# Attention in a decoder layer: maxima rows and softmax denominators turned by small SBUF transfers, outputs scaled by column behind the output product

## What was changed

The maxima of every head but the first go by a transfer from the 128x4 columns into a row of `qaux`, in the order query by query, tile inside; "sq" reads its queries with that stride. "den" now gives, in four products of 32 partitions each, the denominators of a pair, ScalarE copies 256 columns, and a transfer turns them to 128x8 columns; "rc" is one reciprocal of 128x8. "norm" is gone: "wo" works on the unscaled outputs of each head by itself, and "res" adds them, scaled by column, in eight instructions. The score matrices run one tile further ahead, "den" stands behind the last "pv" of the pair, and the last sum leaves its fourth tile to TensorE. SyncE's queue follows PLAN; the loads of `w1` and `w2` stand behind it.

```
-AHEAD = 2
+AHEAD = 3
 LATE = 2
-M_AT = 3
+ROWS_PE = 1
+LATER_AT = 6
...
         put(v + 1, 0, ("pv", p, 0), ("pv", p, 1))
-        put(v + 1, 2, ("pv", p, 2), ("pv", p, 3))
-        put(v + 1, 3, ("pvout", p))
-        put(v + 2, 0, ("den", p))
-        put(v + 2, 2, ("denout", p))
-        put(v + 2, 3, ("rc", p, 0))
-        if v + 4 < H:
-            for c in range(1, QT):
-                put(v + 3, c - 1, ("rc", p, c))
-            put(v + 3, 3, ("norm", p))
-            put(v + 4, 1, ("wo", p))
-            put(v + 4, 3, ("res", p))
...
+        put(v + 1, 2, ("pv", p, 2), ("pv", p, 3), ("den", p))
+        put(v + 1, 3, ("pvout", p), ("denout", p))
+        put(v + 2, 1, ("wo", p))
+        put(v + 2, 3, ("rc", p), ("res", p))
...
                 plan.append(("sq", taken // QT, taken % QT))
+                if taken % QT == QT - 1:
+                    plan.append(("m", taken // QT))
                 taken += 1
-            if t == M_AT and v + 1 < H:
-                plan.append(("m", v + 1))
...
+            def maximum_row(n):
+
+                sp.wait_ge(a_mx, QT * n + QT)
+                sp.dma_start(qaux[MROW:MROW + 1, n % SLOTS].bitcast(F32).rearrange("o (q t) -> o q t", t=QT),
+                             mneg[:, n % 2].bitcast(F32)).then_inc(a_mdma[n % 2], 16)
...
-            score_operands(0)
-            score_operands(job_of(0, 1))
-            score_operands(job_of(1, 0))
-            sp.dma_start(wos[:], wo_att).then_inc(s_wo, 16)
-            score_operands(job_of(1, 1))
...
+            for e in PLAN:
+                if e[0] == "hi" and JOBS[e[1]][0] == "q":
+                    high_operands(e[1])
+                elif e[0] == "lo" and JOBS[e[1]][0] == "q":
+                    low_operands(e[1])
+                    if e[1] == job_of(1, 0):
+                        sp.dma_start(wos[:], wo_att).then_inc(s_wo, 16)
+                elif e[0] == "m" and e[1] >= ROWS_PE:
+                    maximum_row(e[1])
+                elif e[0] == "denout":
+                    sp.wait_ge(a_dens, e[1] + 1)
+                    sp.dma_start(dcols[:].rearrange("q j t -> q (j t)"),
+                                 dsb[0:P:32, 0:2 * P].rearrange("i (m n) -> i m n", m=32)).then_inc(a_dcols, 16)
...
             sp.wait_ge(a_whi, 2)
             sp.wait_ge(a_wlo, 2)
...
-                    nc.tensor.matmul(MAXB[t % 2][:], qaux[0:MROW, u, t * P:(t + 1) * P], khaux[0:MROW, g],
+                    nc.tensor.matmul(MAXB[t % 2][:], qaux[0:MROW, u].rearrange("k (q t) -> k t q", t=QT)[:, t], khaux[0:MROW, g],
                                      start=True, stop=True).then_inc(a_sq, 1)
...
-                    for j in range(2):
-                        ins = nc.tensor.matmul(mb[HD * j:HD * j + HD, :], ones[:], psums[:, (2 * p + j) % 4], start=True, stop=True)
+                    sums = psums[:, 2 * (p % 2):2 * (p % 2) + 2].rearrange("k j (t q) -> k q j t", t=QT)
+                    for n in range(4):
+                        ins = nc.tensor.matmul(mb[32 * n:32 * n + 32, 0:2 * P], ones[:, 0:32], sums[:, 32 * n:32 * n + 32], start=True, stop=True)
...
-                        mb = take(e)
+                        mb = (ROWB, take(e))
                         for t in range(QT):
-                            ins = nc.tensor.matmul(mb[:, t * P:(t + 1) * P], onorm[:, p % 2, t * P:(t + 1) * P], wos[:, p],
-                                                   start=True, stop=True)
+                            for j in range(2):
+                                rows = slice(HD * j, HD * j + HD)
+                                ins = nc.tensor.matmul(mb[j][:, t * P:(t + 1) * P], otsb[rows, p % 2, t * P:(t + 1) * P], wos[rows, p],
+                                                       start=True, stop=True)
...
+                    nc.vector.reciprocal(rlast[:, k].rearrange("p j t -> p (j t)"), src).then_inc(a_rc, 1)
-                elif kind == "norm":
-                    p = e[1]
-                    dve.wait_ge(a_rc, QT * p + QT)
-                    dve.wait_ge(a_outs, p + 1)
-                    nc.vector.tensor_tensor(onorm[:, p % 2], otsb[:, p % 2], rden[:], ALU.mult).then_inc(a_norm, 1)
...
+                        mb = (ROWB, arrived(("wo", p)))
                         for j in range(2):
+                            for t in range(QT):
+                                if t in written and (j, t) != (0, QT - 1):
+                                    dve.wait_ge(s_own, written[t])
+                                ins = nc.vector.scalar_tensor_tensor(out=xres[:, t], in0=mb[j][:, t * P:(t + 1) * P],
+                                                                     scalar=rlast[:, k, j, t:t + 1], in1=xres[:, t], op0=ALU.mult, op1=ALU.add)
...
-                    for t in range(1, QT):
+                    added = QT - (n == H - 1)
+                    for t in range(1, added):
```

More of the change, by code:

```diff
@@ L135, in attention_plan @@
     put(H - 1, 1, ("pv", p, 2), ("pv", p, 3), ("pvout", p), ("den", p))
[L136 to L138 removed]
+    put(H, 0, ("rc", p), ("wo", p, 0))
+    put(H, 0, ("pv", p + 1, 0), ("pv", p + 1, 1), ("pv", p + 1, 2), ("den", p + 1, 0), ("pv", p + 1, 3), ("den", p + 1, 1), ("wo", p + 1, 0), ("wo", p + 1, 1))
+    put(H, 1, ("res", p, 0), ("pvout", p + 1), ("rc", p + 1), ("res", p + 1, 0), ("res", p + 1, 1))
     for v in range(H + 1):
@@ L315, in decoder_kernel @@
         a_sq, a_mx, a_m, a_mrow = sem("a_sq"), sem("a_mx"), sem("a_m"), sem("a_mrow")
+        a_dcols = sem("a_dcols")
+        a_mdma = [sem(f"a_mdma{n}") for n in range(2)]
         a_st, a_exp, a_psum = sem("a_st"), sem("a_exp"), sem("a_psum")
@@ L341, in early_bank, with column_banks, column_tiles @@
             return STB[turned] if i == 1 else OUTB
+        def column_banks(p, half):
+            return MAXB if p == PAIRS - 2 else (MISC, (OUTB, STB[1]))[half]
+        def column_tiles(p, half):
+            return range(QT) if p == PAIRS - 2 else range(2 * half, 2 * half + 2)
         def score_bank(g, t):
@@ L411, in _ @@
             position_rows(1)
-            score_operands(0)
-            score_operands(job_of(0, 1))
-            score_operands(job_of(1, 0))
-            sp.dma_start(wos[:], wo_att).then_inc(s_wo, 16)
-            score_operands(job_of(1, 1))
[L417 to L424, removed]
+            later = [(lncols, ln_cols), (wproj, w_proj), (splitc, split_cols), (gatew, gate_w), (wmv, w_mv)]
+            later += [(dst, src.partition_broadcast(P)) for dst, src in ((box, bo_x), (gateb, gate_b), (eid, expert_id), (mask8, mask))]
+            for e in PLAN:
[11 more added lines that the diff above has]
+                                 dsb[0:P:32, 0:2 * P].rearrange("i (m n) -> i m n", m=32)).then_inc(a_dcols, 16)
+                elif e in (("st", G - 1, QT - 1), ("st", 2 * G - 1, QT - 1)):
+                    position_rows(e[1] // G + 2)
+                elif e[0] == "st" and e[2] == 1 and LATER_AT <= e[1] < LATER_AT + len(later):
+                    dst, src = later[e[1] - LATER_AT]
+                    sp.dma_start(dst[:], src).then_inc(s_later, 16)
             sp.wait_ge(a_whi, 2)
@@ L523, in attention @@
                         keep_warm(8, STB[1])
-                elif kind == "m":
+                elif kind == "m" and e[1] < ROWS_PE:
                     n = e[1]
@@ L563, in attention @@
                     else:
[L564 to L569, removed]
+                        last, at = p == PAIRS - 1, 2 * QT * (p % 2)
+                        if e[2:] == (1,):
+                            pe.wait_ge(a_exp, LAST_EXP)
+                            for t in range(QT):
+                                ins = nc.tensor.matmul(ROWB[:, at + QT + t:at + QT + t + 1], probs[:, (H - 1) % 4, QT - 1, t * P:(t + 1) * P],
+                                                       ones[:, 0:1], start=False, stop=(t == QT - 1))
+                        else:
+                            pe.wait_ge(a_mrow, ROWS_PE)
+                            if last:
+                                pe.wait_ge(a_rc, PAIRS - 1)
+                            else:
+                                pe.wait_ge(a_mfree[turn(("wo", p - 1))[0]], frees(("wo", p - 1)))
                             for j in range(2):
-                                ins = nc.tensor.matmul(mb[:, 2 * t + j:2 * t + j + 1], psums[:, (2 * p + j) % 4, t * P:(t + 1) * P],
-                                                       ones[:, 0:1], start=True, stop=True)
-                        ins.then_inc(done, 1)
+                                for t in range(QT):
+                                    ins = nc.tensor.matmul(ROWB[:, at + QT * j + t:at + QT * j + t + 1], psums[:, (2 * p + j) % 4, t * P:(t + 1) * P],
+                                                           ones[:, 0:1], start=not last or (t, j) == (0, 0), stop=not last)
+                        ins.then_inc(a_den, 1)
                         return
-                    for j in range(2):
```

(70 more changed lines are left out.)

62 lines of the change are left out of this document (21 added, 41 removed).

## The computation

```
B, L, D = 2, 512, 128;  H, KV, HD = 16, 4, 64
xn = layernorm(x)                                  # x: [B, L, D], float32
q, k, v = xn @ Wq, xn @ Wk, xn @ Wv                # 16 query heads, 4 key/value heads
q, k = rope(q), rope(k)
attn = q @ k.T / sqrt(HD) + slopes[h] * (pos_k - pos_q)
attn = softmax(attn, axis=-1)                      # 16 heads, 512 x 512
x = x + (attn @ v).reshape(B, L, H * HD) @ Wo
...                                                # cross-attention, then the feed-forward block
```

## Baseline

| what | before |
|---|---|
| median of 3 runs | 210.59 us (210.2 to 210.83) |
| the profiled execution's own time | 211.35 us |
| its span, slowest core | 209.5 us (cores: 205.9 to 209.5) |
| PE busy | 193.5 us, 92% |
| DVE busy | 149.6 us, 71% |
| ACT busy | 118.0 us, 56% |
| POOL busy | 103.1 us, 49% |
| landing of a 128 KB transfer within SBUF | 2.3 to 2.4 us |
| landing of `w1` (two of 1,024 KB), of `w2` (2,048 KB) | 9.6 us, 17.2 us |

### Its profile

How to read it: one execution, slowest core, us unless ns; L and a number is a source line. 1 busy time by engine, 2 the same in 40 slices (tenths; PEclk the granted TensorE clock), 3 DMA queues, 4 the chain that set the end, 5 groups by cost and what they waited for, 6 DMA issues and landing times. The chain is left out here.

```text
span 209.5 us, 3514 instructions; the slowest of 8 cores (205.9 to 209.5 us)
## 1 busy us (share of the span) xinstructions
PE 193.5 (92%) x1293; PEld 125.7 (60%) x1293; DVE 149.6 (71%) x272; ACT 118.0 (56%) x208; POOL 103.1 (49%) x86
## 2 busy tenths in 40 slices
PE   7599989999999999999999999997899899987994
PEld 7467768745544546536464455575886444466993
DVE  3369946686989989979979978477967886026324
ACT  2258796897989676696466564441315376850020
POOL 7233566659476785774957654908030970001000
PEclk9958995999999999999999999999999999999999
DMA  5983265525404350510699900000000000000000
GB/s 93 249 222 73 57 150 116 136 61 120 21 0 105 75 125 6 119 31 7 147 239 305 325 38 0 0 3 0 0 3 0 3 0 0 3 0 3 0 2 13
DMA packets 8189, 14.94 MB, mean 71 GB/s; under 512 B 1931, under 2 KB 3083, under 8 KB 8012
## 3 DMA queue, kind: packets, MB, share of 16 engines
q1 hardware_dynamic: 8172, 14.72, 29.3%
HBM read 8.36 MB, written 0.07 MB: 40 GB/s over the span
## 5 line engine op out<-in xcount | busy, mean ns | idle before, releaser
L1185 ACT ACTIVATE probs<-bank 128x512 f32<-128x512 f32 x64 | 38.1, 599 | 21.8 <-PE bank L547 20.9
L906 DVE TENSOR_REDUCE mneg<-bank 128x1 fp32r<-128x512 f32 x64 | 42.2, 673 | 10.9 <-PE bank L518 10.7
L1300 POOL TENSOR_TENSOR psums<-psums,probs 128x512 f32<-128x512 f32 x32 | 43.4, 1358 | 11.5 <-ACT probs L1185 10.1
L546 PE MATMUL bank<-qaux,khaux 97*128 97x512 f32 x64 | 29.9, 467 | 2.0 <-ACT probs L1185 1.2
L554 PE MATMUL bank<-probs,vst 128*64 128x512 f32 x128 | 30.8, 604 | 0.0
L608 PE MATMUL bank<-onesb 128*128 128x128 bf16 x360 | 26.3, 233 | 1.2 <-DVE onesb L816 1.1
L1300 POOL TENSOR_TENSOR psums<-probs 128x512 f32<-128x512 f32 x16 | 20.4, 1276 | 13.2 <-ACT probs L1185 13.2
L518 PE MATMUL bank<-khaux,qaux 96*128 96x512 f32 x64 | 26.5, 422 | 0.4 <-DVE mneg L906 0.3
L547 PE MATMUL bank<-qfull,klohi 128*128 128x512 f32 x64 | 26.0, 406 | 0.0
L608 PEld LDWEIGHTS bank<-onesb 128*128 128x128 bf16 x360 | 23.6, 106 | 3.2 <-DVE onesb L816 1.1
L546 PEld LDWEIGHTS bank<-qaux,khaux 97*128 97x128 f32 x64 | 12.5, 195 | 20.4 <-issue 14.9
(11 more groups left out here) (194 smaller groups left out, 327.8 us busy)
## 6 DMA issues: line engine op xcount, KB each, us to landing
qfull<-qhi SPq DMA_DIRECT2D x16, 128.0 KB, 2.4
qfull<-qlo SPq DMA_DIRECT2D x16, 128.0 KB, 2.4
warena<-in_w SPq DMA_DIRECT2D x2, 1024.0 KB, 9.6
w2s<-in_w SPq DMA_DIRECT2D x1, 2048.0 KB, 17.2
qaux<-qhi SPq DMA_DIRECT2D x15, 128.0 KB, 2.3
cossin<-in_cos_sin SPq DMA_DIRECT2D x1, 512.0 KB, 7.3
warena<-in_rest_w SPq DMA_DIRECT2D x1, 512.0 KB, 9.1
prepw<-in_prep_w SPq DMA_DIRECT2D x1, 512.0 KB, 10.6
```

The lines of the kernel that those rows point to most:

```text
L546: nc.tensor.matmul(STB[t % 2][:], khaux[0:MROW + 1, g, keys], qaux[0:MROW + 1, u], start=True, stop=False)
L906: nc.vector.tensor_reduce(mneg[:, n % 2, t:t + 1], MAXB[t % 2][:], AX.X, ALU.max, negate=True).then_inc(a_mx, 1)
L1185: nc.scalar.activation(probs[:, n % 4, t], STB[t % 2][:], ACT.Exp, scale=HD ** -0.5).then_inc(a_exp, 1)
L1300: ins = nc.gpsimd.tensor_tensor(sums, probs[:, n % 4, 0] if t == 1 else sums, probs[:, n % 4, t], ALU.add)
```

## A guess before measuring

TensorE was taken to bound the attention stage: 4.5 us of turning products plus 5.4 of denominators less 0.9 of output products made 9, less 1 for VectorE's burst and 1 for late weights, 7 us: 203.5 us, 198.5 to 209.

## Measured

The kernel now needs 2.0% more time.

The changed kernel takes 215.06 us (median of 4 runs, 214.32 to 215.59) against 210.71 us for the kernel before: a ratio of 1.0198, 95% interval 1.0147 to 1.0249. It is slower, by about 2%: the interval lies above 1 and on both sides of 1.02. The profiled spans of its eight cores are 210.8 to 213.7 us, where they were 205.9 to 209.5.

The account below looks back on a forecast made before the run.

Parts of the forecast that it names:

- TensorE's records without a gap bound the stage, so each product taken out moves the end: Attention stage: TensorE busy without a gap from 84 to 100 us; only shortening its stream or VectorE's waits moves the end.
- The turning products are worth 0.3 us a head: TensorE's four products a head that turn the maxima: removing them saves 0.3 us for each of 15 heads, 4.5 us.
- The denominators get 0.9 us a pair cheaper: Denominator product in four column groups needs about half of 1.08 us, one fill and drain less: 5.4 us over six pairs.
- Half-depth output products cost 0.15 us a pair: Output product as eight half-depth ones that can run side by side on TensorE: charged 0.15 us a pair, 0.9 us.
- VectorE's burst of eight scaled additions gives back 1 us in all: Eight scaled additions a pair, 2.16 us at a stretch, may hold up a maximum and TensorE: 1 us back.
- Weights behind the last maximum row cost 1 us: Expert weights issued some two heads before the end use up nearly all slack of GpSimd's mask and rstd: 1 us.
- The strongest way to the slower side: Rows stuck in the one sync queue and late weights stop TensorE between heads, halving its clock: 214 us; slower 0.12.

## Afterwards

### Why the prediction was wrong

It forecast 203.5 us, 198.5 to 209; 215.06 us were measured, and the sign was wrong. By its own terms some 7 us should have left the stretch from head 3 to head 13; that stretch grew by 1.39 us. The larger part of the measured growth lies behind it, in the tail (from the last score tile to the first transpose behind the attention), which the forecast priced only by the late weights.

**TensorE's records without a gap bound the stage, so each product taken out moves the end: this step failed.** The records did look full (8.00 of 8 us), but the ends of matmuls are modelled, and starts of products showed gaps around the score products (queries on the partitions) whose maxima VectorE takes. With the maxima rows moved to transfers alone, 3.3 us of turning products left the stretch from head 3 to head 13, and it became 0.86 us shorter: gaps around the score products grew from 1.0 to 3.5 us. With only the output products put back to full depth, their 1.2 us less came back as 1.1 us more of such gaps. Two things make them. One is the round from a score product over its maximum on VectorE and back, with two banks (0.7 us ahead of score products before, 1.0 in the changed kernel, 1.6 with the maxima rows alone); what in VectorE's order delays each maximum was not taken apart. The other was not in the forecast: read in steps of four elements, a score product's stationary operand takes 309 ns to load, not 196, and where the load must wait for a maximum it stands in TensorE's stream (0.3 us in all before, 1.3 changed). That load is told from the trace; no run puts it back alone.

**The turning products are worth 0.3 us a head: right in size.** They took 3.32 us for 11 heads.

**The denominators get 0.9 us a pair cheaper: the largest mis-sized term.** A block with its switch took 1.18 us, where it had taken 1.01. The forecast asked of four column groups of 256 columns half the time of two of 512. The groups did start together, four within 0.05 us, but the next four started 0.51 us later, where two of 512 columns took 0.48. In the inner attention of the same trace four groups of 128 columns follow each other after 0.13 us, and full products of 128 columns after 0.11. So groups do run side by side here. The Trainium skill, page "TensorEngine Tiling (Array Packing)", section "Tiling Modes", says that different tiles can execute in parallel; the trace agrees. What differs in the denominators is that the sums are read in steps of 128 elements, so the order of reading is the likely cause; no run tests it alone.

**Half-depth output products cost 0.15 us a pair: they cost 0.28**, 1.09 us against 0.81, plus a longer switch ahead of them (0.33 us or more, not 0.23). They do run side by side, as forecast: two start every 0.112 us, the step of one product of full depth before. The surplus lies at the two ends of the block.

**VectorE's burst of eight scaled additions gives back 1 us in all: not shown to be the burst.** Between head 3 and head 13 the gaps around the score products grew by 1.95 us; with the maxima rows alone, without the burst, they grew by 2.5. Some 1.0 us in either is the longer weight load.

**Weights behind the last maximum row cost 1 us: not in the changed kernel, but as a floor under it.** There rstd (GpSimd's part of the norm ahead of the next stage) waited for the variances on all eight cores. With the last denominators in one block again the tail got shorter, and on six cores rstd waited for the weights; with the maxima rows alone VectorE lost up to 3.04 us to it, and the kernel took 213.71 us.

**The rest of the tail was left out of the sum, and it is the main cause of the slowdown.** Of the 4.66 us that the mean span grew, 3.31 lie there (12.49 to 15.80 us). Two things add up. The last pair's denominators in two blocks cost 1.1 us: with the weights loaded early, the tail at full clock took 13.64 us with two blocks (on the one core that held it) and 12.53 with one. And TensorE's clock fell from 2.4 to 1.2 GHz (granted 1.00 to 0.50) on all eight cores, behind blocks of 16 one-column products of which the change put a further one ahead of the last score tiles: 15.80 - 13.64 is 2.2 us on the mean of this execution. With the same products 128 columns wide no core fell to half and the tail took 14.23 us; with no weight transfer running beside it the clock fell on seven of eight. The page "TensorE: Matmul & The Clock Gate" of the Trainium skill, Part 1, says that the default state is throttled and that activity releases it; the trace agrees (0.50 behind the one-column blocks, 1.00 with full ones).

How firm that is: each count is one profiled execution of eight cores, and at identical work some cores fall and others do not. One such block also stood in the kernel before, where one core in eight fell; with the maxima rows alone it was four behind that one block, and with full-depth output products four behind two blocks. Over all four executions the wide products raised the mean granted clock from 0.978 to 0.984 and took 0.6 us off the mean span.

The strongest way to the slower side was put as rows stuck in the queue and late weights that stop TensorE and halve its clock, at 214 us. The time and the halved clock came true, by luck: neither transfers nor rows stopped TensorE, which was busy with narrow products.

No single repair brought the time back: the wide products gave 214.47 us, one block 215.12, early weights 214.10, early weights with one block 214.03. The slowest of eight cores counts, and whichever end was shortened, another held: the late weights, or a fall of the clock on some core.

### What to carry to other kernels

Before counting a product taken out of a busy TensorE as time, look at the starts of the products, not the busy share: if they wait for each other's engine over two buffers, part of the product comes back as a wait. An operand read in another order is not free: here a weight load grew from 196 to 309 ns, hidden only as long as it could start early. Price the tail by itself, and look there for narrow products ahead of long ones: a block of 16 took 1.95 us with one column, and the granted clock fell behind it; with 128 columns it did not. When loads are moved behind the last use of a queue, compare their landing with the first wait on them: it is the floor under every other gain.

### What was not expected of the hardware

Reading the stationary operand in steps of four elements made a weight load of 96x128 take 309 ns, not 196. Behind a product of 512 columns it is hidden; where TensorE has just waited, the next product comes 0.54 us after the score product, not 0.44.

Fp32 products with one column start 0.112 us apart, and just so with 128 columns: from the first of a block of 16 to the next product behind it took 1.81 us either way ahead of the last score tiles.

With the wide products the four cores of one die stood at a granted 0.81 from about 135 to 140 us, all at once, which is neither of the two levels; it is seen with the maxima rows alone too, at 129 to 136 us on the same die. The Trainium skill, page "TensorE: Matmul & The Clock Gate", Part 1, names a peak-current limiter that takes a whole die to 13/16, which is 0.81; the rows agree with the level and with the die.

The fall of the clock is not the same from core to core: with identical work six cores of the changed kernel fell from about 129 us and two from 138, and with one denominator block four cores fell from about 129 us, while core 0 did not fall at all. With full-depth output products none fell before 135 us.
